# Register loads of the attention walk at the head of a pass on VectorE and ScalarE

## The chip, the cores and the metric

The kernel runs on one core of a Trainium2 chip. The metric is the device time of one execution in microseconds.

## What is computed

The program is a graph network with mixtures of experts over 6250 nodes of 256 features and 100000 edges, in four parts: a graph convolution, a mixture of six experts, a graph attention layer and a mixture of eight experts. The change touches the attention layer alone. With h = x @ W in 4 heads of 64 channels:

```python
h = (x @ W).reshape(N, H, C)
a_src = jnp.einsum('nhc,hc->nh', h, att_src)
a_dst = jnp.einsum('nhc,hc->nh', h, att_dst)
e = jax.nn.leaky_relu(a_src[src] + a_dst[dst], negative_slope=NEG_SLOPE)
m = jax.ops.segment_max(e, dst, num_segments=N)
p = jnp.exp(e - m[dst])
denom = jax.ops.segment_sum(p, dst, num_segments=N)
alpha = p / (denom[dst] + 1e-16)
out = jax.ops.segment_sum(alpha[:, :, None] * h[src], dst, num_segments=N)
```

## The kernel before

Edges are sorted by their target node. The attention walk (`attend`) goes over them in groups of 256 edges (GE = 2 times 128), of which there are 391. A step of the walk takes one group and one tile of 128 target nodes; a group whose edges lie in two tiles is walked in two steps, so there are 440 (STEPS). Which tile (`tile_of`, line 377), which place of the ring of gathered rows (`place_of`, line 380) and how many groups must have landed (`groups_needed`, line 383) is data: each engine reads it from the table `step_rows` in SBUF into a register, with `value_load`.

POOL gathers the source nodes' projected rows (`att_rows`) by indirect DMA, one DMA for 128 edges; SP passes on what has landed (`landed`) and what may be overwritten (`freed`). For each step:

- DVE makes the one-hot matrix of the targets (`one_hot`, line 2282); PE transposes it (`turn`, 2354); ACT copies it to SBUF (`copy_turned`, 2257); PE multiplies it with the table of target logits and maxima (`spread`, 2345).
- ACT copies the source logits out of the gathered rows (`bring_source`, 2264). DVE adds them to the target's (`add_source`, 2290), applies the leaky slope (`bend`, 2296) and subtracts the maximum (`subtract_maximum`, 2302); ACT takes the exponential (`exponent`, 2271).
- DVE multiplies the gathered rows with it (`weigh`, 2310); PE sums by target with the one-hot matrix (`product`, 2362), and then makes two matmuls whose result nobody reads (2366); DVE adds the product to the tile's sums (`add`, 2324).

The order of the work is written out by hand. The helper `steps` gives every stage a lag: in pass i (here called a step of the pipeline) an engine runs, one after the other in the order of its list, each stage for step i less its lag. ACT's list is copy, source, exponent with lags 1, 2, 3; DVE's is one-hot, find tile, add source, add, bend, weigh, subtract with lags 0, 6, 3, 6, 3, 4, 3; PE's is spread, turn, product with lags 2, 1, 5. The first eight of these are written out, then comes a hardware loop (`Fori`, line 2224) of 54 passes with eight steps in each, then a tail. Below, "pass" is one turn of that loop and "step" one of its eight.

[...]

Of the kernel before, what the change touches and what calls it, by code (L numbers as in the profile page):

```python
# [574 lines left out]
def after(eng, sem, value):  # L575

    if not isinstance(value, int) or value > 0:
        eng.wait_ge(sem, value)
# [1599 lines left out]
def attend(nc, a):  # L2178
# [3 lines left out]
    with Stage(nc, "att") as st:  # L2182
        tables = WalkTables(st, a, weights=False)
# [26 lines left out]
        def steps(eng, lags, stages):  # L2210


            end = max(lags)

            def run(t, u):
                i = t * RING + u
                for lag, stage in zip(lags, stages):
                    if isinstance(i, int) and not 0 <= i - lag < STEPS:
                        continue
                    stage(i - lag, (u - lag) % RING, t - (lag > u))  # L2220

            for u in range(RING):
                run(0, u)
            with eng.Fori(1, STEPS // RING) as t:
                for u in range(RING):
                    run(t, u)
            for u in range(end):
                run(STEPS // RING, u)

        @block.sync  # L2230
        def _(sp):
            picks.bring_first(sp)
            tables.load(sp)
            sp.wait_ge(tables.loaded, tables.count)

            def pass_on(g, u):
                picks.bring_next(sp, g, u)
                sp.wait_ge(rows_in[u % RING], landed_by(g, u % RING))
                sp.sem_inc(landed, 1)
                if not isinstance(g, int) or g >= RING // 2:  # L2240
                    done = tables.steps_until_done(sp, g - RING // 2)
                    sp.wait_ge(rows_weighted, done)
                    sp.sem_inc(freed, 1)

            each_group(sp, pass_on, 2 * RING)
# [5 lines left out]
        @block.scalar  # L2251
        def _(act):
            def copy_turned(s, u, ring):
                act.wait_ge(turned, s + 1)

                after(act, logit_ready, s - 1)
                act.activation(hot_turned[:, u % 2, :, :], ps_hot[u % 2][:, :, :], ACT.Copy).then_inc(turned_copied, 1)  # L2257

            def bring_source(s, u, ring):
                place = tables.place_of(act, s)  # L2260
                needed = tables.groups_needed(act, s)
                act.wait_ge(landed, needed)
                after(act, source_added, s - 1)
                act.activation(source[:, u % 2, :, :], rows[:, ds(place, 1), :, D:W1H].rearrange("p o g h -> p (o g) h"),  # L2264
                               ACT.Copy).then_inc(source_brought, 1)

            def exponent(s, u, ring):
                act.wait_ge(z_ready, s + 1)

                after(act, product_ready, s + 1 - WRING)  # L2270
                act.activation(weighted[:, u % WRING, :, D:W1H], z[:, u % 2, :, :], ACT.Exp).then_inc(p_ready, 1)

            act.wait_ge(tables.loaded, tables.count)
            steps(act, (1, 2, 3), (copy_turned, bring_source, exponent))

        @block.vector
        def _(dve):
            def one_hot(s, u, ring):

                after(dve, product_ready, s + 1 - RING)  # L2280
                d = tables.dst[:, ds(s, 1), :].rearrange("p o g -> p (o g)")
                dve.tensor_tensor(hot[:, u, :, :], a.columns[:, None, :].to_broadcast([P, GE, P]),  # L2282
                                  d[:, :, None].to_broadcast([P, GE, P]), ALU.is_equal).then_inc(hot_ready, 1)

            def add_source(s, u, ring):
                dve.wait_ge(logit_ready, s + 1)
                dve.wait_ge(source_brought, s + 1)
                dve.tensor_tensor(z[:, u % 2, :, :], source[:, u % 2, :, :], ps_logit[u % 2][:, :, 0:H], ALU.add  # L2290
                                  ).then_inc(source_added, 1)

            def bend(s, u, ring):
                dve.wait_ge(source_added, s + 1)
                zz = z[:, u % 2, :, :]
                dve.scalar_tensor_tensor(out=zz, in0=zz, scalar=SLOPE, in1=zz, op0=ALU.mult, op1=ALU.max
                                         ).then_inc(bent, 1)

            def subtract_maximum(s, u, ring):
                dve.wait_ge(bent, s + 1)  # L2300
                zz = z[:, u % 2, :, :]
                dve.tensor_tensor(zz, zz, ps_logit[u % 2][:, :, H:2 * H], ALU.subtract).then_inc(z_ready, 1)  # L2302

            def weigh(s, u, ring):
                place = tables.place_of(dve, s)
                dve.wait_ge(p_ready, s + 1)
                x = rows[:, ds(place, 1), :, 0:D].rearrange("p o g (h c) -> p (o g) h c", c=C)
                out = weighted[:, u % WRING, :, 0:D].rearrange("p g (h c) -> p g h c", c=C)
                p = weighted[:, u % WRING, :, D:W1H]
                dve.tensor_tensor(out, x, p[:, :, :, None].to_broadcast([P, GE, H, C]), ALU.mult  # L2310
                                  ).then_inc(rows_weighted, 1)

            tile_of = {}

            def find_tile(s, u, ring):

                tile_of[u] = tables.tile_of(dve, s)

            def add(s, u, ring):
                j = tile_of.pop(u)  # L2320
                dve.wait_ge(product_ready, s + 1)
                after(dve, added, s)
                total = a.sums[:, ds(j, 1), :].rearrange("p o d -> p (o d)")
                dve.tensor_tensor(total, total, part[u % 2][:, :], ALU.add).then_inc(added, 1)  # L2324

            dve.tensor_copy(ident[:, :], a.ident[:, :]).then_inc(table_ready, 1)
            dve.tensor_copy(warm[:, :], a.columns[:, 0:1].to_broadcast([P, 2 * D])).then_inc(table_ready, 1)
            dve.tensor_copy(table[:, :, 0, :], a.attention[:, :, :]).then_inc(table_ready, 1)
            dve.wait_ge(table_ready, 3)
            dve.tensor_tensor(table[:, :, 1, :], a.attention[:, :, :], table[:, :, 0, :].bitcast(F32), ALU.subtract  # L2330
                              ).then_inc(table_ready, 1)
            dve.wait_ge(tables.loaded, tables.count)
            steps(dve, (0, 6, 3, 6, 3, 4, 3),
                  (one_hot, find_tile, add_source, add, bend, weigh, subtract_maximum))

        @block.tensor
        def _(pe):
# [140 lines left out]
```

## Time and profile before

| | us |
|---|---|
| median of 3 runs | 4365.73 (4365.67 to 4366.37) |
| profiled execution, its own time | 4369.81 |
| its span | 4368.0 |
| first `add_source` of the walk, start | 2728.55 |
| last product added to the sums, start | 3809.13 |

PE is busy 72% of the whole span, DVE 62%, POOL 58%, ACT 34%. The attention walk takes 1080 us of it. A row of the timeline gives start and length, then engine, line, operation, what it writes and reads, and in brackets how long the engine idled before it and what ended that: another engine's instruction, or "issue", where the engine waited for nothing that the profile shows, but for its own sequencer. Busy time leaves the sequencers' rows out; they are found by asking for a line.

### The profile page before, as it was taken

The page shows a single profiled execution, that of the slowest core. Times are in us where ns is not written, and L with a number is a line of the kernel's source. Part 1 is how long each engine was busy: PE and PEld are TensorE (multiplying, and loading weights), DVE is VectorE, ACT ScalarE, POOL GpSimd, SP SyncE. Part 2 cuts the span into 40 slices and gives each one's busy share as a digit, 9 for nine tenths or more (in the row PEclk, how much of TensorE's full clock was granted, in tenths as well). Part 3 has the DMA queues.
Part 4 walks back from the last instruction along what each step waited for, and adds up shares of the span by engine and source line. Part 5 has one row for each costly group of instructions (what it writes and reads, how often), then busy time and mean ns, then how long its engine had stood idle before and what let it go on. Part 6 is the DMA issues. An engine that isn't in the chain of part 4 may idle for free. (4 is left out here: it accounts for less than half of the span.)

```text
span 4368.0 us, 88599 instructions
## 1 busy us (share of the span) xinstructions
PE 3140.1 (72%) x16197; PEld 2457.4 (56%) x16198; DVE 2722.1 (62%) x7982; ACT 1480.7 (34%) x3632; POOL 2515.8 (58%) x2504
## 2 busy tenths in 40 slices
PE   2766777665999944799167750999999999835782
PEld 1443444343777733799166640777777777634782
DVE  5333333333788867455679982677777777786555
ACT  1333333333555523566132210222222222212561
POOL 3777777775454427233047764777777777526341
PEclk6778776777999966899599985899999999955896
DMA  5333333333000013332420001333333333223346
GB/s 185 105 104 105 104 105 105 105 105 116 8 14 14 13 47 130 94 96 85 137 58 3 3 3 28 96 98 97 98 98 97 98 97 98 75 59 128 110 125 212
DMA packets 260085, 377.75 MB, mean 86 GB/s; under 512 B 94738, under 2 KB 194343, under 8 KB 259756
## 3 DMA queue, kind: packets, MB, share of 16 engines
q0 software_dynamic: 105312, 262.64, 21.0%
q1 hardware_dynamic: 144092, 112.44, 9.0%
q10 hardware_dynamic: 10608, 1.88, 0.3%
q8 instruction: 24, 0.39, 0.0%
q14 instruction: 49, 0.40, 0.0%
HBM read 295.16 MB, written 81.08 MB: 86 GB/s over the span
## 5 line engine op out<-in xcount | busy, mean ns | idle before, releaser
L458 POOL DMA_INDIRECT att_rows<-projected,att_picked x782 | 780.5, 998 | 316.0 <-issue 223.5
L563 PE MATMUL agg_part<-agg_rows,agg_hot 128*128 x1760 | 688.0, 533 | 315.4 <-ACT agg_rows L513 149.7
L458 POOL DMA_INDIRECT agg_rows<-normed,agg_picked x782 | 745.8, 954 | 282.9 <-issue 213.8
L563 PEld LDWEIGHTS agg_part<-agg_rows,agg_hot 128*128 128x128 f32 x1760 | 405.6, 255 | 597.5 <-issue 544.9
L513 ACT ACTIVATE agg_rows<-agg_rows,agg_group_weight 128x256 f32<-128x256 f32 x782 | 354.8, 501 | 668.3 <-DMA agg_rows<-normed,agg_picked 668.3
L535 DVE TENSOR_TENSOR sums<-sums,agg_part 128x257 f32 x440 | 186.7, 424 | 630.8 <-PE agg_part L563 630.3
L2362 PE MATMUL att_part<-att_weighted,att_hot 128*128 128x260 f32 x1760 | 495.6, 405 | 0.2 <-DVE att_weighted L2310 0.2
L1492 POOL DMA_INDIRECT results<-mix_experts_result,mix_experts_result_id x220 | 213.7, 971 | 375.0 <-DVE mix_experts_result L1584 341.2
L2310 DVE TENSOR_TENSOR att_weighted<-att_rows,att_weighted 128x512 f32<-128x512 f32 x440 | 306.7, 697 | 174.2 <-issue 174.2
L2345 PEld LDWEIGHTS att_ps_logit<-att_table,att_hot_turned 128*128 128x128 f32 x1760 | 243.6, 192 | 264.1 <-issue 262.7
L2366 PE MATMUL att_ps_warm<-att_warm,att_ident 128*128 128x512 f32 x880 | 365.9, 497 | 0.0
L2345 PE MATMUL att_ps_logit<-att_table,att_hot_turned 128*128 x1760 | 277.4, 262 | 79.3 <-DVE att_z L2302 46.8
L1991 POOL DMA_INDIRECT maxima_got<-source_logit,maxima_picked x266 | 277.6, 1043 | 88.2 <-issue 76.8
L2362 PEld LDWEIGHTS att_part<-att_weighted,att_hot 128*128 128x128 f32 x1760 | 301.6, 191 | 28.0 <-DVE att_weighted L2310 1.3
L1128 POOL DMA_INDIRECT slots<-mix_route_row_out,mix_route_slot_id x196 | 194.7, 993 | 166.6 <-DVE mix_route_slot_id L1296 110.5
L2031 PE MATMUL maxima_ps_rows<-maxima_table,maxima_row_hot_turned 128*128 128x196 f32 x1032 | 206.7, 343 | 98.3 <-ACT maxima_row_hot_turned L2014 98.3
L2257 ACT ACTIVATE att_hot_turned<-att_ps_hot 128x256 fp32r<-128x256 f32 x440 | 168.6, 383 | 320.7 <-PE att_ps_hot L2354 315.5
L2264 ACT ACTIVATE att_source<-att_rows 128x8 f32 x440 | 91.8, 209 | 451.6 <-issue 354.2
L2354 PE MATMUL att_ps_hot<-att_ident,att_hot 128*128 128x128 f32 x880 | 162.1, 267 | 102.4 <-DVE att_hot L2282 102.4
L771 POOL TENSOR_TENSOR conv_layer_work<-conv_layer_work,conv_shift 128x1024 f32<-128x1024 f32 x49 | 125.8, 2567 | 189.6 <-ACT conv_layer_work L734 189.6
L2031 PEld LDWEIGHTS maxima_ps_rows<-maxima_table,maxima_row_hot_turned 128*128 128x128 f32 x1032 | 167.9, 190 | 116.3 <-ACT maxima_row_hot_turned L2014 61.3
L2324 DVE TENSOR_TENSOR attention_sums<-attention_sums,att_part 128x260 f32 x440 | 187.0, 425 | 31.1 <-PE att_part L2362 1.3
(364 smaller groups left out, 6829.9 us busy)
## 6 DMA issues: line engine op xcount, KB each, us to landing
mix_experts_rows<-slots SPq DMA_DIRECT2D x110, 258.0 KB
mix_sum_got<-results SPq DMA_DIRECT2D x28, 896.0 KB
agg_rows<-normed,agg_picked POOLq DMA_INDIRECT x782
att_rows<-projected,att_picked POOLq DMA_INDIRECT x782
projected<-attention_sums SPq DMA_DIRECT2D x7, 910.0 KB
nodes<-x SPq DMA_DIRECT2D x7, 896.0 KB, 12.8
normed<-nodes SPq DMA_DIRECT2D x7, 896.0 KB, 5.5
conv_x_in<-x SPq DMA_DIRECT2D x49, 128.0 KB
```

The source lines that it names most:

```text
L458: pool.indirect_dma_start(rows[:, half * U + u, g, 0:width], None, source, bass.IndirectOffsetOnAxis(picks.picked[:, at, u * GE + g:u * GE ...
L513: last = act.activation(x, x, ACT.Copy, scale=tables.weight[:, ds(g, 1), i])
L563: last_mm = pe.matmul(part[u % 2][:, :], hot[:, u % HOT, g, :], rows[:, ds(place, 1), g, :].rearrange("p o d -> p (o d)"), start=(g == 0), ...
L1128: pool.indirect_dma_start(slots, bass.IndirectOffsetOnAxis(slot_id[:, par, i:i + 1].bitcast(U32), 0), row_out[:, par, i // 2, :], None).th ...
L1492: pool.indirect_dma_start(results, bass.IndirectOffsetOnAxis(result_id[:, u, k:k + 1].bitcast(U32), 0), result[:, u % 2, k, :], None).then ...
L1991: pool.indirect_dma_start(got[:, half, c, :], None, a.logit_dram.ap(), bass.IndirectOffsetOnAxis(picked[:, half, c:c + 1].bitcast(U32), 0) ...
L2031: mm = pe.matmul(out, row_hot_turned[:, 1 - par, q, :], table[:, :, :].rearrange("p h a -> p (h a)"), start=True, stop=True)
L2310: dve.tensor_tensor(out, x, p[:, :, :, None].to_broadcast([P, GE, H, C]), ALU.mult).then_inc(rows_weighted, 1)
L2324: dve.tensor_tensor(total, total, part[u % 2][:, :], ALU.add).then_inc(added, 1)
L2345: mm = pe.matmul(ps_logit[u % 2][:, g, :], hot_turned[:, u % 2, g, :], table[:, ds(j, 1), k, :].rearrange("p o d -> p (o d)"), start=k == ...
L2362: mm = pe.matmul(part[u % 2][:, :], hot[:, u, g, :].bitcast(F32), weighted[:, u % WRING, g, :], start=(g == 0), stop=(g == GE - 1))
L2366: pe.matmul(ps_warm[:, :], ident[:, :], warm[:, :], start=True, stop=True)
```

## The change

The read of the ring place moves on DVE from `weigh` into a stage of its own, `find_place`, with the same lag of 4, which comes first in the step. On ACT the two reads of `bring_source` move into `find_source`, with the same lag of 2, first in the step too. The values are handed on in a dictionary while the program is built; on the chip they stay in registers.

```diff
--- before.py
+++ after.py
@@ -2256,9 +2256,13 @@
                 after(act, logit_ready, s - 1)
                 act.activation(hot_turned[:, u % 2, :, :], ps_hot[u % 2][:, :, :], ACT.Copy).then_inc(turned_copied, 1)
 
+            coming = {}
+
+            def find_source(s, u, ring):
+                coming[u] = tables.place_of(act, s), tables.groups_needed(act, s)
+
             def bring_source(s, u, ring):
-                place = tables.place_of(act, s)
-                needed = tables.groups_needed(act, s)
+                place, needed = coming.pop(u)
                 act.wait_ge(landed, needed)
                 after(act, source_added, s - 1)
                 act.activation(source[:, u % 2, :, :], rows[:, ds(place, 1), :, D:W1H].rearrange("p o g h -> p (o g) h"),
@@ -2271,7 +2275,7 @@
                 act.activation(weighted[:, u % WRING, :, D:W1H], z[:, u % 2, :, :], ACT.Exp).then_inc(p_ready, 1)
 
             act.wait_ge(tables.loaded, tables.count)
-            steps(act, (1, 2, 3), (copy_turned, bring_source, exponent))
+            steps(act, (2, 1, 2, 3), (find_source, copy_turned, bring_source, exponent))
 
         @block.vector
         def _(dve):
@@ -2302,7 +2306,7 @@
                 dve.tensor_tensor(zz, zz, ps_logit[u % 2][:, :, H:2 * H], ALU.subtract).then_inc(z_ready, 1)
 
             def weigh(s, u, ring):
-                place = tables.place_of(dve, s)
+                place = place_of.pop(u)
                 dve.wait_ge(p_ready, s + 1)
                 x = rows[:, ds(place, 1), :, 0:D].rearrange("p o g (h c) -> p (o g) h c", c=C)
                 out = weighted[:, u % WRING, :, 0:D].rearrange("p g (h c) -> p g h c", c=C)
@@ -2310,7 +2314,11 @@
                 dve.tensor_tensor(out, x, p[:, :, :, None].to_broadcast([P, GE, H, C]), ALU.mult
                                   ).then_inc(rows_weighted, 1)
 
-            tile_of = {}
+            tile_of, place_of = {}, {}
+
+            def find_place(s, u, ring):
+
+                place_of[u] = tables.place_of(dve, s)
 
             def find_tile(s, u, ring):
 
@@ -2330,8 +2338,8 @@
             dve.tensor_tensor(table[:, :, 1, :], a.attention[:, :, :], table[:, :, 0, :].bitcast(F32), ALU.subtract
                               ).then_inc(table_ready, 1)
             dve.wait_ge(tables.loaded, tables.count)
-            steps(dve, (0, 6, 3, 6, 3, 4, 3),
-                  (one_hot, find_tile, add_source, add, bend, weigh, subtract_maximum))
+            steps(dve, (4, 0, 6, 3, 6, 3, 4, 3),
+                  (find_place, one_hot, find_tile, add_source, add, bend, weigh, subtract_maximum))
 
         @block.tensor
         def _(pe):
```

What comes from this on DVE, in an ordinary step of the loop. The rows of before run from the addition to the sums, through bend (2296), weighting (2310) and subtraction (2302), to the next step's one-hot (2282) and its tile load (377):

```order
L2324 ISA
L2324 TENSOR_TENSOR attention_sums<-attention_sums,att_part 128x260
L2296 SCALAR_TENSOR_TENSOR att_z<-att_z 128x8
L380 ISA
L380 TENSOR_LOAD att_step_rows
L380 ISA x2
L2310 ISA
L2310 TENSOR_TENSOR att_weighted<-att_rows,att_weighted 128x2x256
L2302 TENSOR_TENSOR att_z<-att_z,att_ps_logit 128x8
L2282 ISA
L2282 TENSOR_TENSOR att_hot<-columns,att_step_dst 128x256
L377 ISA
```

And with the change, where the same instructions have lines 2332, 2300, 2314, 2306 and 2286:

```order
L2332 TENSOR_TENSOR attention_sums<-attention_sums,att_part 128x260
L2300 SCALAR_TENSOR_TENSOR att_z<-att_z 128x8
L2314 ISA
L2314 TENSOR_TENSOR att_weighted<-att_rows,att_weighted 128x2x256
L2306 TENSOR_TENSOR att_z<-att_z,att_ps_logit 128x8
L380 ISA
L380 TENSOR_LOAD att_step_rows
L380 ISA x2
L2286 ISA
L2286 TENSOR_TENSOR att_hot<-columns,att_step_dst 128x256
L377 ISA
L377 TENSOR_LOAD att_step_rows
```

The place load (380) stood between bend and weighting; it now stands between subtraction and one-hot, directly ahead of one-hot and tile load.

On ACT, in an ordinary step, before; exponent (2271), copy (2257), source (2264):

```order
L2271 ACTIVATE att_weighted<-att_z 128x2x4
L2254 REGISTER_ALU
L2257 ACTIVATE att_hot_turned<-att_ps_hot 128x256
L380 ISA
L380 TENSOR_LOAD att_step_rows
L380 ISA x2
L383 ISA
L383 TENSOR_LOAD att_step_rows
L383 ISA x2
L2264 ISA
L2264 ACTIVATE att_source<-att_rows 128x8
L578 REGISTER_ALU
```

And with the change (2275, 2257, 2268):

```order
L578 REGISTER_ALU
L2275 ACTIVATE att_weighted<-att_z 128x2x4
L380 ISA
L380 TENSOR_LOAD att_step_rows
L380 ISA x2
L383 ISA
L383 TENSOR_LOAD att_step_rows
L383 ISA x2
L2254 REGISTER_ALU
L2257 ACTIVATE att_hot_turned<-att_ps_hot 128x256
L2268 ISA
L2268 ACTIVATE att_source<-att_rows 128x8
```

Both loads (380, 383) stood between copy and source; they now stand between the exponent of one step and the copy of the next.

## Rows read from the trace of the kernel before

**Rows 1.** Windows (us, busy times, clock, DMA share, GB/s): maxima stage; walk.
```profile
2300.00:2400.00 100.00, 71.48 (x445) 62.98 (x445) 100.00 (x186) 22.14 (x38) 76.44 (x75) 1.00 0.06 3
2776.00:3787.00 1011.00, 937.65 (x4988) 711.79 (x4988) 742.52 (x2496) 296.33 (x1248) 737.94 (x739) 1.00 0.37 98
```

**Rows 2.** Groups by line, same stretch: gather, and weighting on DVE.
```profile
L458 POOL DMA_INDIRECT att_rows<-projected,att_picked x739 | 737.9, 999 | 273.3 <-issue 211.5 <-SPq L2243 61.8
L2310 DVE TENSOR_TENSOR att_weighted<-att_rows,att_weighted 128x512 f32<-128x512 f32 x416 | 290.0, 697 | 164.8 <-issue 164.8
```

**Rows 3.** Timeline (start, length, engine, line, op): `add_source`, twice, 52 passes apart.
```profile
2776.56 0.16 DVE L2290 TENSOR_TENSOR att_z<-att_source,att_ps_logit 128x8 f32<-128x8 f32 x1
...
3788.65 0.16 DVE L2290 TENSOR_TENSOR att_z<-att_source,att_ps_logit 128x8 f32<-128x8 f32 x1
```

**Rows 4.** Timeline of DVE over half a pass of the loop, cut.
```profile
3214.14 0.16 DVE L2290 TENSOR_TENSOR att_z<-att_source,att_ps_logit 128x8 f32<-128x8 f32 x1 [0.15 <-ACT att_source L2264]
...
3215.25 0.69 DVE L2310 TENSOR_TENSOR att_weighted<-att_rows,att_weighted 128x512 f32<-128x512 f32 x1 [0.34 <-issue]
...
3216.00 0.43 DVE L2282 TENSOR_TENSOR att_hot<-columns,att_step_dst 128x256 fp32r<-128x256 f32 x1
3216.89 0.16 DVE L2290 TENSOR_TENSOR att_z<-att_source,att_ps_logit 128x8 f32<-128x8 f32 x1 [0.46 <-PE att_ps_logit L2345]
...
3218.76 0.15 DVE L2302 TENSOR_TENSOR att_z<-att_z,att_ps_logit 128x8 f32<-128x8 f32 x1
...
3219.35 0.16 DVE L2290 TENSOR_TENSOR att_z<-att_source,att_ps_logit 128x8 f32<-128x8 f32 x1
...
3221.84 0.16 DVE L2290 TENSOR_TENSOR att_z<-att_source,att_ps_logit 128x8 f32<-128x8 f32 x1 [0.21 <-ACT att_source L2264]
...
3222.40 0.16 DVE L2296 SCALAR_TENSOR_TENSOR att_z<-att_z 128x8 f32<-128x8 f32 x1
3222.95 0.69 DVE L2310 TENSOR_TENSOR att_weighted<-att_rows,att_weighted 128x512 f32<-128x512 f32 x1 [0.39 <-issue]
...
3223.63 0.42 DVE L2282 TENSOR_TENSOR att_hot<-columns,att_step_dst 128x256 fp32r<-128x256 f32 x1
3224.15 0.16 DVE L2290 TENSOR_TENSOR att_z<-att_source,att_ps_logit 128x8 f32<-128x8 f32 x1
```

**Rows 5.** Timeline of DVE in an early step, before sums are added.
```profile
2730.43 0.16 DVE L2290 TENSOR_TENSOR att_z<-att_source,att_ps_logit 128x8 f32<-128x8 f32 x1 [0.98 <-ACT att_source L2264]
2730.63 0.17 DVE L2296 SCALAR_TENSOR_TENSOR att_z<-att_z 128x8 f32<-128x8 f32 x1
2731.42 0.69 DVE L2310 TENSOR_TENSOR att_weighted<-att_rows,att_weighted 128x512 f32<-128x512 f32 x1 [0.62 <-issue]
```

**Rows 6.** Line 380, DVE's sequencer (min/median/max ns, first/last start), step of 3221.84.
```profile
L380 DVEq FUSED_REGOPS  x2: 57/124/190, 3222.1 to 3222.5; - x2
L380 DVEq TENSOR_LOAD <-att_step_rows x1: 303/303/303, 3222.2 to 3222.2; - x1
```

**Rows 7.** Timeline of ACT, one step.
```profile
3187.37 0.19 ACT L2271 ACTIVATE att_weighted<-att_z 128x8 f32<-128x8 f32 x1
3188.20 0.38 ACT L2257 ACTIVATE att_hot_turned<-att_ps_hot 128x256 fp32r<-128x256 f32 x1 [0.63 <-PE att_ps_hot L2354]
3189.60 0.21 ACT L2264 ACTIVATE att_source<-att_rows 128x8 f32 x1 [1.02 <-issue]
```

**Rows 8.** Line 380 on ACT's sequencer, the same step.
```profile
L380 ACTq FUSED_REGOPS  x2: 46/99/152, 3188.2 to 3188.6; - x2
```

**Rows 9.** Timeline of PE, two steps.
```profile
3213.90 0.63 PE L2345 MATMUL att_ps_logit<-att_table,att_hot_turned 128*128 x4
3214.39 0.37 PE L2354 MATMUL att_ps_hot<-att_ident,att_hot 128*128 128x128 f32 x2
3216.15 0.64 PE L2345 MATMUL att_ps_logit<-att_table,att_hot_turned 128*128 x4
3219.16 0.51 PE L2345 MATMUL att_ps_logit<-att_table,att_hot_turned 128*128 x3 [0.73 <-DVE att_z L2302]
```

## Prediction

> **What bounds the kernel now.** [...] No engine is full, so the pace is a chain over several engines. Two equal places of DVE's stream lie 1012.09 us and 52 passes of the loop apart [rows 3], so a pass of eight steps takes 19.46 us and a step 2.43 us on average.
>
> The timeline of DVE [rows 4] gives the single steps, from one `add_source` to the next: 2.75, 2.46, 2.49 and 2.31 us; the five steps of a pass after the third average 2.35, what is left of 19.46. The first holds the loop's branch. In most steps it is ACT's `source` that releases `add_source`, as the rows at 3214.14 and 3221.84 say in their brackets. That source is late because ACT, after the start of `copy_turned`, takes 1.40 us to reach it: 3188.20 to 3189.60 [rows 7], and nearly all of that is two register loads on its sequencer. So in these steps a loop over two steps sets the time: DVE's subtraction, PE's spread and turn, ACT's copy, ACT's two loads, the source, DVE's addition, DVE's place load, the weighting. In the first two steps of a pass no ACT is named: there I read DVE's own sequencer as the bound, with the branch and an extra register row or two on it (PE's spread is named at 3216.89 because it ended shortly before: 3216.15 and 0.64 [rows 9]). The group of the weighting says the same of every step: 416 times DVE idles before it, 164.8 us in all, 0.40 each, by "issue" [rows 2], which is the place load.
>
> **What a load costs.** The place load is a row of address arithmetic (57 ns), the TENSOR_LOAD (0.30 us), another row of arithmetic (190 ns) and an assertion, with handovers between them [rows 6]. It starts at 3222.1, when `bend` (3222.40 [rows 4]) has not begun: the sequencer is ahead of the engine, and so half of the load is hidden now.
>
> **What the change does to that.** It removes nothing: 440 place loads on DVE and 880 loads on ACT stay, all as long as before. It moves them. The DMAs, POOL's gathers, SP's queue and PE's instructions keep their order.
>
> *ACT.* The two loads no longer lie between copy and source but behind the exponent. The source then follows the copy at once, about 1.0 us earlier [rows 7]. The new order's price is that the loads (1.40 less the handover, say 1.25 us) start only after the exponent, which waits for DVE's subtraction. Counted from that subtraction's end, PE needs 0.25 us to its next spread (3218.91 to 3219.16 [rows 4, 9]) and from there 0.86 to the end of the turn (3213.90 to 3214.76 [rows 9]), so the copy could start after 1.1 us and now starts after about 1.3. The copied tile is wanted only by the spread after the next subtraction, 2.4 us on, and is ready at 1.7. The 0.2 us is thus hidden under 0.7, and would cost 0.2 a step if that cover were gone. ACT leaves the chain.
>
> *DVE.* Here the cover is lost. `subtract_maximum` is the last instruction of a step and waits for `bend` to have finished. Today, when the sequencer gets to it, `bend` is long done, as the place load lay between. After the change the sequencer meets it at once and, if such a wait holds the sequencer, it stands there until `bend` is done, and both loads follow: place, `one_hot`, tile, `add_source`. Does it hold? On ACT the copy waits for PE and idles 0.63 us [rows 7], and the first row of line 380 behind it starts at 3188.2, with the copy, not with the exponent at 3187.4 [rows 8]. On DVE, early in the stage, `bend` waits for `add_source` (ends 2730.59), starts at 2730.63, and the weighting follows 0.79 later [rows 5]; in the even part `bend`'s start to the weighting's is 0.55 [rows 4], since the load is begun ahead of it. So yes.
>
> [...]
>
> The new step, in three pieces:
> - `add_source` to the end of `bend`: 3221.84 to 3222.56 is 0.72 us [rows 4].
> - End of `bend` to `one_hot`: release 0.04, and 0.79 from there to an instruction behind a place load [rows 5], plus 0.09 for the first address row, which that early load lacks: 0.92. The even part gives less: from the load's first row at 3222.1 [rows 6] to the weighting at 3222.95 is 0.85, and with the release 0.89. I take 0.90. The engine is no limit there: weighting and subtraction occupy it for 0.68 (3222.95 to 3223.63 [rows 4]).
> - `one_hot` to `add_source` when nothing but the sequencer holds it: 3216.00 to 3216.89 is 0.89 [rows 4], less about 0.07 for an extra register row that only the first two steps of a pass have: 0.82. In an ordinary step it is 0.52 now (3223.63 to 3224.15), as `one_hot` is issued well ahead of its start.
>
> Sum 2.44; the smaller readings give 2.43. I take 2.43 for five of the eight steps. The third has one more register row ahead of `bend`, 0.07: 2.50. The first two are bound by the sequencer already, so I take their measured length and move the load's start: from 0.27 us after `add_source` to 0.76 (0.72 and the release), 0.49 later. Off come the handing over of the weighting and its address row, which now go ahead under cover (0.13 to 0.25, an estimate from the handovers in the 0.85 above, whose rows fill only 0.57), and at the branch an address row (0.09): 2.46 becomes 2.69 and 2.75 becomes 2.96. A pass is 5 x 2.43 + 2.50 + 2.69 + 2.96 = 20.30 us, 0.84 over 19.46; 52 passes give 43.7 us. The first two passes, which wait for gathered rows, and the tail I take as unchanged.
>
> The profiled execution took 4369.81 us (span 4368.0), 4.1 above the median of 4365.73; the sum is a difference from the former and I add it to the median: **4409 us**, 1.0% slower. What is late next: PE needs 2.25 us a step when it runs without a gap (3213.90 to 3216.15 [rows 9]), so it waits 0.2 us a step more. POOL gains room: 1.30 us a gather with its issue [rows 2].
>
> Bounds. The starts in rows 6 are shown to 0.1 us, so the middle piece may be 0.05 shorter: over eight steps a pass of 19.90, +23 us; with 2.46 (0.92 in the middle piece) and 0.1 more in them it is 20.7, +63 us. Nothing here can turn into a gain as long as the sequencer stands at the wait.
>
> **Rivals.**
> 1. *The sequencer runs past the wait.* Then the load starts 0.49 us earlier than in my sum, about the handing over of weighting and subtraction (0.18) later than now, and DVE's own loop is 2.43 - 0.49 + 0.18 = 2.12 us, without ACT's loads in any chain. PE's 2.25 and POOL's 2 x 1.30 us a group (391 groups in 440 steps: 2.31 a step) bind instead. Eight times 2.31 and some of the branch make a pass of 18.6 us, 0.86 less than now: -45 us, **4321**. For it: DVE's rows at the wait are few. Against: rows 5, 7 and 8. Chance 0.10. [...]
> 2. *No difference.* The releases on DVE come somewhat sooner than the rows' ends say, so ordinary steps stay at 2.35, what the two-step loop costs now, and only the two branch steps grow, by 0.1 each: +10 us at most, some **4370**. For it: new and old ordinary step differ by only 0.08 us. Against: three pieces would each have to be short. Chance 0.05.
> 3. *PE's clock falls* as PE idles more, and every matmul takes twice as long: over a hundred us slower. Against: in the maxima stage PE is busy only 71% with the clock at 1.00 [rows 1]; here it would be 89%. Chance 0.02.
>
> That the change is not what it says is ruled out by the order of the instructions.
>
> **Numbers.** Forecast 0.83, rivals 0.10, 0.05, 0.02. A measurement of this kernel tells about 0.2% (8.7 us) from no change. Faster 0.10; same 0.06, rival 2 and a crumb of the forecast; slower 0.84. The range takes in the bounds and a little of the low side: 4386 to 4430.
>
> **What would show it.** Right: the 0.40 us of idle before the weighting is gone and stands before `one_hot` and `add_source` instead, the latter by "issue"; ordinary steps of 2.43 us, the branch step near 2.95; line 380's rows on DVE start just after `bend`'s end; ACT's source directly behind its copy. Wrong: line 380's rows start while `bend` still runs (rival 1), or a pass stays under 19.7 us (rival 2), or PE's clock is under 1.00 (rival 3).

## The result, and the profile after

The changed kernel takes 4402.13 us (median of 4 runs, 4401.04 to 4405.67), the kernel before in the same series 4365.7. The ratio is 1.0085, with a 95% interval of 1.0073 to 1.0098: 0.85% slower, against a forecast of 4409 (1.0%) in a range of 4386 to 4430.

A pass of the loop has become longer in every one of 52 passes alike (19.42 to 19.51 us before, 20.31 to 20.41 now). Timeline of DVE, the first and last of the same places as in [rows 3]:

```profile
2763.62 0.16 DVE L2294 TENSOR_TENSOR att_z<-att_source,att_ps_logit 128x8 f32<-128x8 f32 x1 [0.39 <-PE att_ps_logit L2353]
```

```profile
3821.12 0.16 DVE L2294 TENSOR_TENSOR att_z<-att_source,att_ps_logit 128x8 f32<-128x8 f32 x1 [0.38 <-PE att_ps_logit L2353]
```

1057.50 us over 52 is 20.34 us a pass, against 19.46 before. The single steps, in the timeline that answers to [rows 4]:

```profile
3223.78 0.16 DVE L2294 TENSOR_TENSOR att_z<-att_source,att_ps_logit 128x8 f32<-128x8 f32 x1 [0.46 <-issue]
...
3226.47 0.16 DVE L2294 TENSOR_TENSOR att_z<-att_source,att_ps_logit 128x8 f32<-128x8 f32 x1 [0.58 <-PE att_ps_logit L2353]
...
3228.98 0.17 DVE L2294 TENSOR_TENSOR att_z<-att_source,att_ps_logit 128x8 f32<-128x8 f32 x1 [0.39 <-PE att_ps_logit L2353]
...
3229.54 0.16 DVE L2300 SCALAR_TENSOR_TENSOR att_z<-att_z 128x8 f32<-128x8 f32 x1
3229.61 0.68 DVE L2314 TENSOR_TENSOR att_weighted<-att_rows,att_weighted 128x512 f32<-128x512 f32 x1
...
3230.60 0.42 DVE L2286 TENSOR_TENSOR att_hot<-columns,att_step_dst 128x256 fp32r<-128x256 f32 x1 [0.23 <-issue]
3231.41 0.16 DVE L2294 TENSOR_TENSOR att_z<-att_source,att_ps_logit 128x8 f32<-128x8 f32 x1 [0.39 <-PE att_ps_logit L2353]
```

The ordinary step is 2.43 us (3228.98 to 3231.41): 0.72 from `add_source` to `bend`'s end (3229.70), 0.90 from there to `one_hot`, 0.81 to the next `add_source`. The second and third steps of the pass are 2.69 and 2.51, the first, with the loop's branch, 2.96. The weighting follows `bend` at once. Line 380 on DVE's sequencer in that step; behind these rows stands one more, a SEQ_ASSERT of 23 ns at 3230.4, called the assertion here, and the list of instructions has the four as ISA, TENSOR_LOAD and ISA x2:

```profile
L380 DVEq FUSED_REGOPS  x2: 57/124/190, 3229.7 to 3230.2; - x2
L380 DVEq TENSOR_LOAD <-att_step_rows x1: 302/302/302, 3229.8 to 3229.8; - x1
```

Its first row starts at 3229.7, with `bend`'s end, where in [rows 6] it started 0.3 us ahead of `bend`'s start. The groups by line over the stretch of [rows 2] show where the idle time went, and that POOL waits more for freed places (110.4 us, 61.8 before):

```profile
L2314 DVE TENSOR_TENSOR att_weighted<-att_rows,att_weighted 128x512 f32<-128x512 f32 x398 | 272.7, 685 | 0.0
```

```profile
L2286 DVE TENSOR_TENSOR att_hot<-columns,att_step_dst 128x256 fp32r<-128x256 f32 x398 | 169.2, 425 | 113.4 <-issue 113.4
```

```profile
L458 POOL DMA_INDIRECT att_rows<-projected,att_picked x710 | 701.3, 988 | 310.5 <-issue 200.1 <-SPq L2243 110.4
```

The bracket of `add_source` names PE's spread 348 times of 398, and "issue" 50 times. In the step of 3231.41 PE's spread ended at 3231.24, and the tile load's assertion on DVE's sequencer starts after that, at 3231.3, so by these rows the sequencer came last:

```profile
3230.62 0.62 PE L2353 MATMUL att_ps_logit<-att_table,att_hot_turned 128*128 x4 [0.17 <-issue]
```

```profile
L377 DVEq SEQ_ASSERT  x1: 23/23/23, 3231.3 to 3231.3; - x1
```

On ACT, the source (3229.71) now runs right behind the copy, without a load between them; the loads lie between exponent and copy:

```profile
3228.05 0.21 ACT L2275 ACTIVATE att_weighted<-att_z 128x8 f32<-128x8 f32 x1 [0.83 <-DVE att_z L2306]
3229.43 0.38 ACT L2257 ACTIVATE att_hot_turned<-att_ps_hot 128x256 fp32r<-128x256 f32 x1 [1.17 <-PE att_ps_hot L2362]
3229.71 0.20 ACT L2268 ACTIVATE att_source<-att_rows 128x8 f32 x1
```

The copy's bracket names PE, but PE's turn had ended 0.40 us earlier, at 3229.03. What came last was the second load (line 383), whose assertion is at 3229.2:

```profile
3228.66 0.37 PE L2362 MATMUL att_ps_hot<-att_ident,att_hot 128*128 128x128 f32 x2
```

```profile
L383 ACTq SEQ_ASSERT  x1: 18/18/18, 3229.2 to 3229.2; - x1
```

Experiment 1 shows that this delay of the copy costs nothing in a pass.

### The profile page after: what moved, and what is told of

It is laid out like the page before. It is cut to its first block and busy times, and to the rows that moved or that the text cites. A ratio compares the mean times of both kernels' runs of the same rounds, so it can differ in the third digit from the quotient of the medians.

```text
span 4400.1 us, 88545 instructions
## 1 busy us (share of the span) xinstructions
PE 3136.7 (71%) x16197; PEld 2447.0 (56%) x16198; DVE 2713.1 (62%) x7982; ACT 1470.6 (33%) x3632; POOL 2509.1 (57%) x2504
## 5 line engine op out<-in xcount | busy, mean ns | idle before, releaser
L563 PE MATMUL agg_part<-agg_rows,agg_hot 128*128 x1760 | 697.3, 538 | 307.3 <-ACT agg_rows L513 144.6
L2286 DVE TENSOR_TENSOR att_hot<-columns,att_step_dst 128x256 fp32r<-128x256 f32 x440 | 186.9, 425 | 127.2 <-issue 123.8
```

Source lines behind the costliest of these rows:

```text
L563: last_mm = pe.matmul(part[u % 2][:, :], hot[:, u % HOT, g, :], rows[:, ds(place, 1), g, :].rearrange("p o d -> p (o d)"), start=(g == 0), ...
```

## Experiments

All are measured beside the kernel before. "First 16" is the time from the first `add_source` to that of step 17, "pass" the mean of the 52 that follow, both from the timelines of DVE. The walk's length is the first 16, 52 passes and a tail up to the last `add_source` of 15.8 to 16.5 us (20.7 in the fourth, 22.7 in the fifth). Times are medians, "first 16" and "pass" are read from the one profiled execution of each kernel.

| kernel | time, us | ratio (95% interval) | first 16 | pass |
|---|---|---|---|---|
| before | 4365.7 | 1 | 48.0 | 19.46 |
| changed | 4402.1 | 1.0085 (1.0073 to 1.0098) | 40.9 | 20.34 |
| 1. DVE's half | 4409.9 | 1.0101 (1.0085 to 1.0118) | 47.9 | 20.33 |
| 2. ACT's half | 4326.4 | 0.9910 (0.9893 to 0.9926) | 47.8 | 18.85 |
| 3. load ahead of the wait | 4317.0 | 0.9891 (0.9874 to 0.9907) | 37.7 | 18.72 |
| 4. place read twice | 4689.3 | one run | 48.9 | 25.53 |
| 5. kernel 3, one unread matmul | 4725.6 | 1.0834 (1.0819 to 1.0849) | 48.5 | 26.29 |
| 6. load before add | 4397.3 | one run | 40.2 | 20.22 |
| changed, again | 4405.0 | one run | 40.9 | 20.34 |
| before, again | 4364.9 | one run | 49.1 | 19.46 |

**1. DVE's half alone.** ACT's list is that of before, DVE's that of the change:

```diff
-            steps(act, (2, 1, 2, 3), (find_source, copy_turned, bring_source, exponent))
+            steps(act, (1, 2, 3), (copy_turned, bring_source, exponent))
```

> Only DVE's half of the change: the place load at the head of the step, ACT's two loads between copy and source as before. Theory A (the subtraction's wait for bend holds DVE's sequencer, so the place load loses its cover): the whole loss is in this half. A pass of the loop takes 20.3 us as with the full change, ordinary steps 2.43, and the time is 4402 give or take 5. ACT's later source stays hidden, as the two-step loop over PE and ACT now has no place load in it. Theory B (ACT's half costs the time, because its loads now begin only behind the exponent): this kernel is back near 4366, pass 19.5.

The pass is 20.33 us, as with the full change. The loss is in DVE's half, and theory B falls. The time misses the stated 4402 give or take 5: the 7.8 us above the full change are in the first 16 steps, 7.0 longer; more on them below.

**2. ACT's half alone.** DVE's list is that of before:

```diff
-            steps(dve, (4, 0, 6, 3, 6, 3, 4, 3),
-                  (find_place, one_hot, find_tile, add_source, add, bend, weigh, subtract_maximum))
+            steps(dve, (0, 6, 3, 6, 3, 4, 3),
+                  (one_hot, find_tile, add_source, add, bend, weigh, subtract_maximum))
```

> Only ACT's half: its two loads behind the exponent, DVE's place load between bend and weighting as before. Theory A: the two-step loop loses about 1.25 us of loads and no longer binds; DVE's sequencer needs 2.12 us a step, PE 2.25, POOL 2.31 on average, a pass comes down from 19.46 to 18.6 us, about 45 us gained: 4321, 4310 to 4335. Theory B: slower than before by some 35 us. Theory C (both halves gain nothing alone, the walk is bound by POOL's gathers): 4366.

It gains: 4326, inside the stated 4310 to 4335, with a pass of 18.85 us where 18.6 was expected. That pass is from the slowest of its four executions (4336.3 us). Alone this half takes about 0.6 us off a pass; with DVE's half beside it nothing of this is left. What binds now is, by the rows, POOL. The group of its gathers in this kernel, between 2776 and 3700 us, and its waits there (total, times, longest):

```profile
L458 POOL DMA_INDIRECT att_rows<-projected,att_picked x692 | 713.1, 1031 | 210.9 <-issue 179.8 <-SPq L2243 31.1
```

```profile
POOL att_rows L458 <- issue: 179.8, 590, 0.3
POOL att_rows L458 <- SPq L2243: 31.1, 102, 0.3
```

No gap between two gathers is longer than 0.3 us, and all of them are about that long (211 us over 692), whichever of the two the profile names: POOL goes from one gather to the next without stopping for a freed place. In the same stretch of the kernel before it waits up to 2.0 us.

**3. The load ahead of the wait.** The full change with one swap: the place load is issued before the subtraction instead of after it.

```diff
-            steps(dve, (4, 0, 6, 3, 6, 3, 4, 3),
-                  (find_place, one_hot, find_tile, add_source, add, bend, weigh, subtract_maximum))
+            steps(dve, (4, 4, 0, 6, 3, 6, 3, 4),
+                  (find_place, subtract_maximum, one_hot, find_tile, add_source, add, bend, weigh))
```

> The full change with one thing swapped on DVE: the place load stands ahead of the subtraction instead of behind it, so that the sequencer does not meet the subtraction's wait for bend before it has issued the load. Same loads, same number. Theory A: the 0.49 us a step of cover come back, DVE's sequencer needs 2.12 us a step, the load's first row starts before bend, and the time is that of ACT's half alone, 4321 give or take 10. Rival D (the sequencer is not held by the wait; the loss comes from two loads in a row around one_hot, which delay one_hot and add_source wherever the wait stands): no change from 4402.

4317, and it beats both kernels: 1.1% faster than before. The same loads, the same number of them, and on DVE the same compute instructions in the same order; only the load and the waiting subtraction have changed places. (The subtraction is now written in the list of the next step, with a lag of 4 instead of 3, and so comes at the same point of the order.) Its timeline of DVE and line 380 in one step:

```profile
3245.17 0.16 DVE L2294 TENSOR_TENSOR att_z<-att_source,att_ps_logit 128x8 f32<-128x8 f32 x1 [0.57 <-PE att_ps_logit L2353]
3245.46 0.43 DVE L2332 TENSOR_TENSOR attention_sums<-attention_sums,att_part 128x260 f32 x1
3245.80 0.16 DVE L2300 SCALAR_TENSOR_TENSOR att_z<-att_z 128x8 f32<-128x8 f32 x1
3245.88 0.68 DVE L2314 TENSOR_TENSOR att_weighted<-att_rows,att_weighted 128x512 f32<-128x512 f32 x1
3246.48 0.15 DVE L2306 TENSOR_TENSOR att_z<-att_z,att_ps_logit 128x8 f32<-128x8 f32 x1
3246.55 0.42 DVE L2286 TENSOR_TENSOR att_hot<-columns,att_step_dst 128x256 fp32r<-128x256 f32 x1
```

```profile
L380 DVEq FUSED_REGOPS  x2: 57/124/190, 3245.7 to 3246.1; - x2
```

The load's first row is at 3245.7, before `bend` starts (3245.80), not after it ends; weighting, subtraction and `one_hot` run without a gap. The step of 2.12 us is there too (3247.45 to 3249.57), between steps in which ACT's source waits for SP's word that rows have landed (`[0.67 <-SPq L2239]` ahead of the source at 3247.14):

```profile
3247.45 0.16 DVE L2294 TENSOR_TENSOR att_z<-att_source,att_ps_logit 128x8 f32<-128x8 f32 x1 [0.48 <-ACT att_source L2268]
...
3249.57 0.16 DVE L2294 TENSOR_TENSOR att_z<-att_source,att_ps_logit 128x8 f32<-128x8 f32 x1 [0.34 <-issue]
```

This decides between theory A and rival D. The intervals of kernels 2 and 3 touch (0.9893 to 0.9926, 0.9874 to 0.9907); that 3 is the better of the two is likely, not shown. Of its lead in the profiled executions 10.2 us lie in the first 16 steps and 6.5 in the 52 passes, and the latter may be no more than the slow execution of kernel 2. In kernel 3, too, no gap between gathers is longer than 0.3 us. So the swap is worth 85 us against the changed kernel, but beyond what ACT's half gives alone nothing is shown.

**4. The place read twice.**

```diff
             def find_place(s, u, ring):
 
+                tables.place_of(dve, s)
                 place_of[u] = tables.place_of(dve, s)
```

> The full change with the place read twice in find_place, the first value unused. Theory A: DVE's sequencer is the only bound, so a second load is paid in full: TENSOR_LOAD 0.30, arithmetic 0.19, assertion and handovers, about 0.64 us a step, 440 steps: 280 us more than 4402, about 4684. If something else bound the step (ACT, PE, POOL), part of it would be hidden: below 4600.

4689.3: a pass of 25.53 us is 5.19 over the changed kernel's, 0.65 us for each load. Nothing hides it: DVE's sequencer is the whole bound at the head of the step.

**5. One unread matmul less.** Kernel 3, with the two unread matmuls a step cut to one:

```diff
-                for n in range(2):
+                for n in range(1):
                     pe.matmul(ps_warm[:, :], ident[:, :], warm[:, :], start=True, stop=True)
```

> The kernel with the load ahead of the wait (4317), with one unread matmul a step instead of two. PE then has 0.2 us less work a step, 2.05 instead of 2.25. Theory P (POOL's gathers bind now, 1.30 us each, and the ring's freeing): no change, 4317 give or take 5, and the gathers' pace stays as it is. Theory Q (PE's 2.25 us binds now): ordinary steps fall to 2.12 and the pass from 18.8 to about 18.0, some 40 us: 4277. It also shows whether PE's clock holds at 1.00 with less work: if not, it is slower than 4317.

Neither theory was tested, as the side question took over: the clock never rises in the walk, and the kernel is 8.3% slower than before. Its window, in the columns of [rows 1]:

```profile
2776.00:3700.00 924.00, 924.00 (x3094) 788.65 (x3093) 479.07 (x1687) 163.16 (x843) 495.21 (x499) 0.50 0.27 72
```

PE's granted clock is 0.50 in the whole stretch, and PE, busy all of it (924.00 us), is the bound. That POOL binds kernels 2 and 3 rests on their rows; no run changes POOL's work.

**6. The load before add.** The place load between `add_source` and `add`:

```diff
-            steps(dve, (4, 0, 6, 3, 6, 3, 4, 3),
-                  (find_place, one_hot, find_tile, add_source, add, bend, weigh, subtract_maximum))
+            steps(dve, (0, 6, 3, 4, 6, 3, 4, 3),
+                  (one_hot, find_tile, add_source, find_place, add, bend, weigh, subtract_maximum))
```

> The full change with the place load between add_source and add instead of at the head. It is again ahead of the wait of the subtraction, but it stands in the way of add and bend. Theory A counts the sequencer: add starts only behind the load, about 0.97 us after add_source, bend ends at 1.47, the subtraction is let go at 1.52, and the tile load's 0.78 and one_hot's row follow: an ordinary step of 2.50 us, a pass of 20.8, about 4428 (4415 to 4440). If only the place at the head were harmful (rival D: two loads around one_hot), it would be near 4317.

4397, far from 4317, so rival D falls here too. But theory A's number is missed: 18 us below the stated 4415, and 5 us faster than the changed kernel where 13 us or more slower was stated. Timeline of DVE:

```profile
3105.84 0.16 DVE L2294 TENSOR_TENSOR att_z<-att_source,att_ps_logit 128x8 f32<-128x8 f32 x1
3106.76 0.43 DVE L2332 TENSOR_TENSOR attention_sums<-attention_sums,att_part 128x260 f32 x1 [0.76 <-issue]
3107.10 0.16 DVE L2300 SCALAR_TENSOR_TENSOR att_z<-att_z 128x8 f32<-128x8 f32 x1
...
3108.25 0.16 DVE L2294 TENSOR_TENSOR att_z<-att_source,att_ps_logit 128x8 f32<-128x8 f32 x1
```

`add` starts 0.92 us after `add_source` (0.97 stated), `bend` ends at 1.42 (1.47), and the step is 2.41 (2.50): 0.05 of the miss lies ahead of `add` and 0.04 behind `bend`; why these two pieces are shorter no run shows. Of the three places tried (the head of the step, ahead of the subtraction, ahead of `add`) only the second wins, and with it stands what the place has to do here: the load must be issued ahead of the wait, while the engine still has work that is already issued. Ahead of `add` it has none: DVE idles 0.76 us.

**The two kernels again**, for a second profile of each.

> The changed kernel once more, for a second profile. In the first profile the clock rose at 2731 us and the first 16 steps took 40.9 us, against 2760 and 48.0 before the change. If the change sets this, the second profile shows the same; if the clock's rise comes by chance, it lies elsewhere and the first 16 steps follow it, while passes stay at 20.34 us.

> The kernel before once more, for the same question: if the clock's rise is chance, it may come early here too, with the first 16 steps nearer to 41 us, and passes at 19.46 us as before.

Passes of 20.34 and 19.46 come back, and so do the first 16 steps, 40.9 and 49.1. The windows tell why. Before, again, and changed, again:

```profile
2732.00:2740.00 8.00, 8.00 (x28) 6.84 (x29) 3.96 (x13) 1.39 (x6) 5.90 (x7) 0.50 0.37 100
2740.00:2750.00 10.00, 10.00 (x32) 8.36 (x32) 4.64 (x18) 2.09 (x9) 7.87 (x8) 0.50 0.43 109
2750.00:2760.00 10.00, 10.00 (x39) 8.54 (x38) 4.78 (x17) 1.77 (x7) 5.22 (x7) 0.57 0.26 69
```

```profile
2732.00:2740.00 8.00, 8.00 (x46) 6.82 (x44) 5.13 (x17) 1.97 (x9) 6.25 (x6) 0.90 0.38 100
2740.00:2750.00 10.00, 8.43 (x45) 6.22 (x43) 6.64 (x23) 2.62 (x12) 7.68 (x8) 1.00 0.37 97
```

In both the clock starts the stage at 0.50. With the full change it rises some 8 us after the first `add_source`, in the kernel before 31 to 35. Before the rise the kernel before is bound by PE: in the first two rows PE is busy for the whole 18 us, at 0.50. Its steps 4 to 10 take 3.4 to 4.0 us there, those of the changed kernel 2.4 to 3.1. The difference comes again in the second profile of each, so it is no chance of one execution. The clock rose early, at 2731 to 2736 us, in all five profiles with both halves' loads moved and two unread matmuls (the changed kernel twice, kernels 3, 4 and 6), and late, at 2755 to 2763, in the four others (the kernel before twice, kernels 1 and 2); in kernel 5 it never rose. What in the first steps sets it stays open; that PE is busy without a gap is not it, as the kernel before shows for 18 us on end.

## Why the prediction was right, and where it was off

The change is slower, in the range, and for the reason given: the place load loses its cover behind the waiting subtraction. One term was mis-sized, and some of the agreement in the pass is luck.

- **What bounds the kernel before** (a loop over two steps with ACT's loads in it): in [rows 1] no engine is busy all of the 1011 us, PE most of it with 93%. That ACT's loads are in the binding chain is shown by experiment 2, in which only they leave it and a pass falls from 19.46 to 18.85 us. The first two steps of a pass, read as DVE's own, stay at 2.75 and 2.48 on average, as said. "In most steps it is ACT's `source` that releases `add_source`" is too much: between 2776 and 3787 us the profile names ACT 156 times of 416.
- **ACT's half is hidden:** confirmed. The pass of the full change and that of DVE's half agree to 0.01 us. The copy is held up by 0.40 us, where 0.2 was forecast; the forecast cover of 0.7 is enough for either.
- **The wait holds the sequencer:** confirmed by experiment 3 and by the start of line 380's rows. In the changed kernel the load's first row starts at 3229.7, when `bend` ends, although only the weighting and the waiting subtraction stand ahead of it. The prediction's rival 1, in which the sequencer runs past the wait, puts the changed kernel at 4321, and it takes 4402; the kernel with the load ahead of the wait, where nothing has to be passed, takes 4317.
- **The step's three pieces:** 0.72, 0.90 and 0.82 forecast; 0.72, 0.90 and 0.81 measured. The pass was forecast at 20.30 and is 20.34; 52 passes give 45.4 us, not 43.7.
- **The first two steps of a pass** were forecast at 2.96 and 2.69, and are 2.96 and 2.69. This is partly luck: both sums take off the same term, given as 0.13 to 0.25, but one takes 0.19 and the other 0.26. The extra register row, taken at 0.07, is an ALU_OP of 40 ns on DVE's sequencer (line 2288 of the kernel before, 104 times in the 52 passes).
- **"The first two passes ... and the tail I take as unchanged":** this is the mis-sized term. The first 16 steps became 7.1 us shorter (48.0 to 40.9), the tail 0.4 longer. The walk is 38.6 us longer (1114.5 against 1075.9), and the medians differ by 36.4, where 43.7 was forecast. Nearly all of the 7.1 us (6.7) lie in steps 4 to 10, in which PE's clock is at 0.50 before and, from 2731 us on, at 1.00 with the change. The prediction says that these passes "wait for gathered rows"; in steps 4 to 10 of the kernel before it is PE at the lower clock.
- **What would show it:** the idle time moved as said, but the bracket of `add_source` names PE, not "issue".
- **Rival 3** (the clock falls) did not come about: the clock is 1.00 in the changed kernel's walk from 2735 us on, with PE busy 89% as forecast. But the argument against it was weak. The maxima stage keeps 1.00 at PE busy 71%, and kernel 4, at 77%, has dips: see below. Nor does every matmul take twice as long at 0.50: between 2776 and 3700 us the median of a matmul of the product is 642 ns in kernel 5 (0.50) against 383 in kernel 3 (1.00), of the spread 354 against 253, of the unread ones 995 against 490.

## What to carry to other kernels

In this walk a register load costs DVE's sequencer 0.65 us (experiment 4), and was hidden only where it was issued while the engine still worked on what was issued earlier (4317 us in experiment 3, against 4402 in the changed kernel and 4397 in experiment 6). So its place in this walk is ahead of the first instruction that has to wait for an unfinished one, and behind enough issued work: the head of a step is neither, as the step before it ends with a wait. Before moving loads, write down for each engine where its sequencer stands and what is still queued; and try each engine's half alone, as here one of two gained 0.9% and the other lost 1.0%.

## What was not expected of the hardware

The second unread matmul decides at which clock the walk runs (the two together take 0.82 us of a step at full clock, so one is some 0.4, not the 0.2 that I stated). With two, kernel 3 gets from 0.50 to 1.00 at 2734 us and keeps it through the walk, to 3760; with one instead of two and nothing else changed, the clock stays at 0.50 through the walk, although PE is then busy without a gap (924.00 of 924.00 us), and the kernel takes 408 us more. Why one fewer keeps it low no run shows. And in the kernel with the place read twice, whose steps are 3.19 us, PE is busy 77% between 2776 and 3700 us at a mean clock of 0.92, with dips like the one in the last row:

```profile
2829.00:2873.00 44.00, 31.73 (x172) 24.25 (x171) 23.97 (x81) 9.64 (x43) 22.69 (x24) 1.00 0.27 72
2873.00:2880.00 7.00, 6.72 (x24) 5.30 (x23) 4.24 (x16) 1.30 (x7) 4.21 (x6) 0.52 0.28 76
```

Ahead of the dip PE is busy 72% (31.73 of 44 us). In the changed kernel, at steps of 2.54 us on average, every stretch of 10 us from 2740 us on is at 1.00. The dips cost kernel 4 next to nothing, as its passes all take 25.51 to 25.58 us.
